# Gated cross-attention with a mixture of experts: a norm's power ahead of a weight residue on GpSimd, and two moves on TensorE and ScalarE

## The chip, the cores and the metric

The kernel runs on one core of a Trainium2 chip. The metric is the device time of one execution in microseconds. A core has TensorE (PE in the profile, with its weight loads as PEld), VectorE (DVE), ScalarE (ACT), GpSimd (POOL) and SyncE (SP), which here only issues transfers. Each engine works through its own instruction list in order, and waits on semaphores that the others raise.

## The reference

There are 2 batches of 512 tokens with 128 features, and a context of 77 rows for each batch.

```
x = x + tanh(g_xattn) * softmax((LN(x) Wq + bq)(ctx Wk + bk)^T * 128**-0.5) (ctx Wv + bv)
s = LN(x) gate_w^T                           # 8 experts, the best 2 are kept, softmax over the 2
x = x + tanh(g_ffn) * sum_e p_e * (silu(h1_e) * h2_e) w3_e^T,   h12_e = LN(x) w12_e^T
```

LN is a layer norm without weights. The hidden size of an expert is 256. All experts are computed for all tokens, and each is weighted with its probability, which is zero for six of eight.

## The kernel before, in words

A batch is four tiles of 128 tokens. The attention works token tile by token tile: scores `sim`, their negated maximum `top` on VectorE, the exponentials `e_row` with their sum on ScalarE, a transpose on TensorE into `ps_e`, a copy to `e_col` on ScalarE, and the attended rows `ps_o` on TensorE (`attend`). VectorE adds them to x (`residual_tile`, L498), takes the statistics (`part_stats`, `variances`), GpSimd raises the variance to the power -0.5 (`power`, L276, tensor `rstd`), VectorE normalises (`normalise_half`, L508, tensor `x2_n`, x_n in the rows), TensorE transposes, and ScalarE and VectorE split the result into a rounded part `x2_hi` (L345) and its rest `x2_lo` (L514). Batch 0 does this in two halves of two tiles, each with a power of its own: `power(2)` and `power(3)`; `power(4)` is that of batch 1.

The experts are cut into 16 halves of 128 hidden features, so 32 steps for two batches. A weight w is likewise `w_hi` (a rounded copy by ScalarE, `w_high`, L327) and `w_lo` (the rest by GpSimd, `w_low`, L281). A step multiplies three pairs for each of h1 and h2 (`up`, six passes of 512 columns), then goes through `silu` on ScalarE (L408), `glu` and `hid` on VectorE (L562, L572), `hid_hi` on ScalarE (L414) and `hid_lo` on GpSimd (L287), and eight steps later into `down` (L790 to L794), three passes more. Steps 0 and 1 of `up` are cut into half columns and laid among the transposes of batch 0.

The gate's scores of batch 0 are not made from the normalised x. They are the last 8 columns of the attended rows, times the inverse sum, plus the products of x with the centred gate weights: these are the eight small matmuls L841 into `ps_xg`, which ScalarE copies to `xg` (L388), and VectorE joins the two in `score_0` (L502). `ps_xg` is the bank PBb, and the first two transposes of x_n use that bank too. `score_0(0)` reads the bank H1b and `score_0(1)` the bank H2a, both of which the first `up` passes overwrite.

The attention of batch 1 is laid among the second half of batch 0 and the first steps: its exponentials run on ScalarE (`exps(1, i)`) before the switch to the table of silu (L401). `keep_warm` is a matmul of zeros into a bank that is free.

Everything is one list for each engine, written by hand. The weights come in five transfers, of 2, 2, 4, 4 and 4 expert halves.

Of the kernel before, what the change touches and what calls it, by code (L numbers as in the profile page):

```python
# [11 lines left out]
P = 128  # L12
B = 2
T = 4
# [3 lines left out]
E = 8  # L18
HALVES = 2 * E
# [55 lines left out]
def build(nc, x, params_a, params_q, params_b, weights, out, scratch_0, scratch):  # L75
# [3 lines left out]
    with ExitStack() as ctx:  # L79
# [176 lines left out]
        def _(pool):  # L256
# [17 lines left out]
            def power(k, batch, which_tiles):  # L274
                pool.wait_ge(s_var, k + 1)
                pool.tensor_tensor(out=rstd[:, batch, which_tiles], in0=var_eps[:, batch, which_tiles],  # L276
                                   in1=minus_half[:, which_tiles], op=ALU.pow).then_inc(s_rstd, 1)

            def w_low(h):
                pool.wait_ge(s_whi, h + 1)  # L280
                pool.tensor_tensor(out=w_lo[:, h], in0=w_raw[:, h], in1=w_hi[:, h], op=ALU.subtract).then_inc(s_wlo, 1)  # L281
# [13 lines left out]
            power(0, 0, slice(0, T))  # L295
            power(1, 1, slice(0, T))
            w_low(0)
            w_low(1)
            pool.wait_ge(s_gates, 1)
            pool.tensor_scalar(half_gate[:, 0:1], gates[:, 1:2], 0.5, None, ALU.mult).then_inc(s_gp, 1)  # L300
            pool.tensor_scalar(half_gate[:, 1:2], gates[:, 1:2], -0.5, None, ALU.mult).then_inc(s_gp, 1)
            power(2, 2, HALF_TILES[0])
            power(3, 2, HALF_TILES[1])
            pool.wait_ge(s_xn, T)
            for h in range(2, 11):
# [13 lines left out]
        def _(act):  # L319
# [9 lines left out]
            def x_columns(b):  # L329
                act.wait_ge(s_xt, b + 1)  # L330
                act.activation(x_col[:, b], ps_x[b][:], ACT.Copy).then_inc(s_xc, 1)

            def exps(b, i, tops):
                act.wait_ge(s_top, tops)
                act.activation(e_row[:, b, i], sim[:, b, i], ACT.Exp, bias=top[:, b, i:i + 1],
                               accum_out=e_sum[:, b, i:i + 1]).then_inc(s_exp, 1)
# [47 lines left out]
            exp_columns(0, 1, 1, 1)  # L384
            exps(0, 2, 3)
            exps(0, 3, 4)
            act.wait_ge(s_xgps, 1)
            act.activation(xg[:].rearrange("p i e -> p (i e)"), ps_xg[:, 0:T * E], ACT.Copy).then_inc(s_xg, 1)  # L388
            exp_columns(0, 2, 2, 2)
            x_columns(1)  # L390
            w_high(1)
            for h in range(2, 5):
                w_high(h)
            x2_high(0, 0, HALF_COLS[0])
            exps(1, 0, T + 1)
            exps(1, 1, T + 1)
            w_high(5)
            x2_high(0, 1, HALF_COLS[1])
            exps(1, 2, T + 2)
            exps(1, 3, T + 2)  # L400
            act.activation(table_load[:], minus_half[:], ACT.Silu)  # L401
            exp_columns(1, 3, 0, T)

# [12 lines left out]
            for s in range(STEPS):  # L416
# [3 lines left out]
                        bring(g)  # L420
                if s == 0:
                    gap(0)
                if 6 + s < HALVES:
                    w_high(6 + s)
                if s == 3:
                    prob_columns(0)
                if s == 4:
# [28 lines left out]
        def _(dve):  # L456
# [163 lines left out]
            variances(B, HALF_TILES[0])  # L620
            dve.wait_ge(s_exp, T)
            inverses(0, HALF_TILES[1])
            dve.wait_ge(s_o, 2)
            dve.wait_ge(s_xg, 1)
            score_0(0)
            score_0(1)
            all_noted()
            dve.wait_ge(s_o, 3)
            residual_tile(0, 2)
# [1 line left out]
            all_noted()  # L631
            part_stats(B, 2, x2[:, 0, 2])
            normalise_half(0)
            part_stats(B, 3, x2[:, 0, 3])
            variances(B, HALF_TILES[1])
            score_0(2)
            score_0(3)
            x2_low(0, 0, HALF_COLS[0])
            normalise_half(1)
            dve.wait_ge(s_rstd, 2)  # L640
# [67 lines left out]
        def _(pe):  # L708
# [121 lines left out]
            def exp_transpose_0(i):  # L830
                pe.wait_ge(s_exp, i + 1)
                return exp_transpose(0, i)

            exp_transpose_0(0).then_inc(s_et, 1)
            exp_transpose_0(1).then_inc(s_et, 1)
            pe.wait_ge(s_v, 1)
            for i in range(2):
                pe.wait_ge(s_ec, i + 1)
                attend(0, i).then_inc(s_o, 1)
            for i in range(T):  # L840
                last = pe.matmul(ps_xg[:, i * E:(i + 1) * E], x_col[:, 0, i * P:(i + 1) * P], gate_c, start=True, stop=True)  # L841
            last.then_inc(s_xgps, 1)
            exp_transpose_0(2)
            exp_transpose_0(3).then_inc(s_et, 1)
            x_transposes(1)
            pe.wait_ge(s_ec, 3)
            attend(0, 2)
            attend(0, 3).then_inc(s_o, 1)
            keep_warm(1, PB[0])
            pe.wait_ge(s_xc, 2)  # L850
            for i in range(T):
                last = score(1, i)
            last.then_inc(s_sim, 1)
            x2_transpose(0, 0)
            x2_transpose(0, 1).then_inc(s_x2t, 1)

            first, second = HALF_COLS
            pe.wait_ge(s_wlo, 1)
            pe.wait_ge(s_xhi, 1)
            pe.wait_ge(s_sc0, 2)  # L860
            for part in range(2):
                up_part(0, part, False, x2_hi, first, start=True)
                up_part(0, part, True, x2_hi, first)
            pe.wait_ge(s_wlo, 2)
            pe.wait_ge(s_sc0, 4)
            for part in range(2):
                up_part(1, part, False, x2_hi, first, start=True)
                up_part(1, part, True, x2_hi, first)
            x2_transpose(0, 2)
# [17 lines left out]
            for s in range(STEPS):  # L887
                if s >= 2:
                    up(s)
                if s == 1:  # L890
                    pe.wait_ge(s_exp, 2 * T)
                    for i in range(T):
                        last = exp_transpose(1, i)
                    last.then_inc(s_et, 1)
                if s == 2:
                    pe.wait_ge(s_ec, 4)
                    for i in range(T):
                        last = attend(1, i)
                    last.then_inc(s_o, 1)
# [72 lines left out]
```

## Time and profile before

| | us |
|---|---|
| median of 3 runs | 99.56 (99.28 to 100.4) |
| profiled execution, its own time | 99.7 |
| span of its trace | 97.9 |
| TensorE busy | 88.9 (91%) |
| TensorE weight loads busy | 71.6 (73%) |
| ScalarE busy | 65.1 (67%) |
| VectorE busy | 64.2 (66%) |
| GpSimd busy | 64.1 (65%) |
| mean granted TensorE clock | 0.983 of full |

Busy shares are averages over stages with different limits. The span falls into the attention and the first steps, in which every engine waits for others, a long stretch of steps, and a short end. The page's line of 40 slices shows where an engine has gaps; the chain of waits, followed back from the last instruction, says which work set the end.

### The profile page before, as it was taken

What the parts mean: (1) busy time and instruction counts of PE and PEld (TensorE: products, weight loads), DVE (VectorE), ACT (ScalarE), POOL (GpSimd) and SP (SyncE); (2) the same over time, 40 slices, a digit from 0 to 9 for tenths busy, and PEclk for the clock granted to TensorE, in tenths of its full rate; (3) what the DMA queues carried; (4) which work ended last, traced back from release to release, by engine and by line L of the source; (5) the groups of instructions that cost most, each with busy time, mean ns of one, the idle gap of its engine ahead of it and who ended that gap; (6) DMA issues with size and microseconds to landing.
All of it is one profiled execution on the core that took longest, in us unless ns stands there. A gap on an engine that the chain in (4) does not pass through costs nothing.

```text
span 97.9 us, 1494 instructions
## 1 busy us (share of the span) xinstructions
PE 88.9 (91%) x427; PEld 71.6 (73%) x427; DVE 64.2 (66%) x185; ACT 65.1 (67%) x144; POOL 64.1 (65%) x69
## 2 busy tenths in 40 slices
PE   5998972988999998999999999999999999999970
PEld 4586861976767756778888878888888888888950
DVE  2289746654689997557569846476866799677031
ACT  5057691249999789968459766278899669882120
POOL 6857154791298099999994656409978598998000
PEclk9999998599999999999999999999999999999999
DMA  2959990000000283000000000798000020000002
GB/s 41 254 196 271 417 422 18 0 7 0 0 0 7 92 314 133 0 0 0 0 0 7 0 0 10 179 343 338 0 0 7 0 86 24 0 0 0 0 13 94
DMA packets 2776, 8.01 MB, mean 82 GB/s; under 512 B 320, under 2 KB 960, under 8 KB 2768
## 3 DMA queue, kind: packets, MB, share of 16 engines
q1 hardware_dynamic: 2624, 7.77, 23.1%
q10 hardware_dynamic: 144, 0.15, 0.5%
q8 instruction: 3, 0.05, 0.2%
q14 instruction: 5, 0.04, 0.1%
HBM read 7.36 MB, written 0.56 MB: 81 GB/s over the span
## 4 chain that ended last, share of the span: by engine, by line
PE 61%; DVE 11%; ACT 10%; POOL 6%; DMA 5%; issue 4%; SPq 1%; ACTq 0%; DVEq 0%; POOLq 0%
PE H1a L757 9%; PE H2a L757 8%; PE H1b L757 8%; PE H2b L757 8%; DMA x_in<-x 5%; PE Ya L790 4%; PE Ya L794 4%; PE Ya L792 4%; PE Yb L790 3%; PE Yb L794 3%; PE Yb L792 3%; POOL rstd L276 2%; ACT w_hi L327 2%; POOL w_lo L281 2%; DVE glu L562 2%
## 5 line engine op out<-in xcount | busy, mean ns | idle before, releaser
L287 POOL TENSOR_TENSOR hid_lo<-hid,hid_hi 128x512 fp32r<-128x512 f32 x31 | 39.7, 1301 | 10.8 <-ACT hid_hi L414 10.8
L281 POOL TENSOR_TENSOR w_lo<-w_raw,w_hi 128x384 fp32r<-128x384 f32 x16 | 16.0, 1019 | 8.3 <-ACT w_hi L327 7.4
L414 ACT ACTIVATE hid_hi<-hid 128x512 fp32r<-128x512 f32 x32 | 19.4, 623 | 2.1 <-DVE hid L572 2.1
L562 DVE TENSOR_TENSOR glu<-silu,H2a 128x512 f32<-128x512 f32 x16 | 11.0, 688 | 12.1 <-ACT silu L408 9.6
L562 DVE TENSOR_TENSOR glu<-silu,H2b 128x512 f32<-128x512 f32 x15 | 10.3, 686 | 4.6 <-ACT silu L408 3.8
L408 ACT ACTIVATE silu<-H1b 128x512 f32<-128x512 f32 x15 | 8.9, 594 | 6.6 <-PE H1b L757 6.6
L408 ACT ACTIVATE silu<-H1a 128x512 f32<-128x512 f32 x16 | 9.5, 592 | 4.9 <-PE H1a L757 4.8
L572 DVE TENSOR_TENSOR hid<-glu,PBa 128x512 f32<-128x512 f32 x16 | 10.9, 682 | 0.4 <-ACT PBa L367 0.3
L572 DVE TENSOR_TENSOR hid<-glu,PBb 128x512 f32<-128x512 f32 x16 | 10.6, 681 | 0.1
L276 POOL TENSOR_TENSOR rstd<-var_eps,minus_half 128x4 f32<-128x4 f32 (+1 forms) x5 | 4.5, 901 | 5.7 <-DVE var_eps L481 5.7
L757 PE MATMUL H1a<-x_hi,w_hi 128*128 128x512 f32 (+1 forms) x17 | 7.2, 426 | 1.0 <-issue 0.5
L327 ACT ACTIVATE w_hi<-w_raw 128x384 fp32r<-128x384 f32 x16 | 8.0, 517 | 0.0
L790 PE MATMUL Ya<-hid_hi,w_hi 128*128 128x512 f32 x16 | 6.6, 414 | 0.4 <-POOL hid_lo L287 0.4
L757 PE MATMUL H1a<-x_lo,w_hi 128*128 128x512 f32 (+1 forms) x17 | 6.7, 394 | 0.0
L757 PE MATMUL H1b<-x_hi,w_hi 128*128 128x512 f32 (+1 forms) x16 | 6.4, 403 | 0.2 <-DVE glu L562 0.2
L757 PE MATMUL H2a<-x_hi,w_hi 128*128 128x512 f32 (+1 forms) x17 | 6.6, 388 | 0.0
L757 PE MATMUL H1a<-x_hi,w_lo 128*128 128x512 f32 (+1 forms) x17 | 6.6, 388 | 0.0
L757 PE MATMUL H2a<-x_hi,w_lo 128*128 128x512 f32 (+1 forms) x17 | 6.6, 387 | 0.0
L757 PE MATMUL H2a<-x_lo,w_hi 128*128 128x512 f32 (+1 forms) x17 | 6.5, 380 | 0.0
L794 PE MATMUL Ya<-hid_hi,w_lo 128*128 128x512 f32 x16 | 6.3, 393 | 0.0
L792 PE MATMUL Ya<-hid_lo,w_hi 128*128 128x512 f32 x16 | 6.2, 390 | 0.0
L757 PE MATMUL H2b<-x_hi,w_hi 128*128 128x512 f32 (+1 forms) x16 | 6.2, 388 | 0.0
(220 smaller groups left out, 210.9 us busy)
## 6 DMA issues: line engine op xcount, KB each, us to landing
spread_b<-scratch SPq DMA_DIRECT2D x5, 512.0 KB, 4.8
w_raw<-weights SPq DMA_DIRECT2D x3, 768.0 KB, 6.2
w_raw<-weights SPq DMA_DIRECT2D x2, 384.0 KB, 4.1
spread_b<-scratch SPq DMA_DIRECT2D x1, 768.0 KB, 5.6
x_in<-x SPq DMA_DIRECT2D x2, 256.0 KB, 3.9
out<-x_n SPq DMA_DIRECT2D x1, 256.0 KB, 2.0
out<-x_n SPq DMA_DIRECT2D x2, 128.0 KB, 1.7
par_a<-params_a ACTq DMA_DIRECT2D x1, 142.0 KB, 3.4
```

The source lines that it names most:

```text
L276: pool.tensor_tensor(out=rstd[:, batch, which_tiles], in0=var_eps[:, batch, which_tiles], in1=minus_half[:, which_tiles], op=ALU.pow).then ...
L281: pool.tensor_tensor(out=w_lo[:, h], in0=w_raw[:, h], in1=w_hi[:, h], op=ALU.subtract).then_inc(s_wlo, 1)
L287: pool.tensor_tensor(out=hid_lo[:, s % RING], in0=hid[:, s % SHORT], in1=hid_hi[:, s % RING], op=ALU.subtract).then_inc(s_hlo, 1)
L327: act.activation(w_hi[:, h], w_raw[:, h], ACT.Copy).then_inc(s_whi, 1)
L408: act.activation(silu[:, s % SHORT], H1[bank_of(s)][:], ACT.Silu).then_inc(s_silu, 1)
L414: act.activation(hid_hi[:, s % RING], hid[:, s % SHORT], ACT.Copy).then_inc(s_hhi, 1)
L562: dve.tensor_tensor(glu[:, s % RING], silu[:, s % SHORT], H2[bank_of(s)][:], ALU.mult).then_inc(s_glu, 1)
L572: dve.tensor_tensor(hid[:, s % SHORT], glu[:, s % RING], PB[s // 2 % 2][:], ALU.mult).then_inc(s_hid, 1)
L757: return pe.matmul(bank_[:, cols], weights_, x_part[:, b, cols], start=start, stop=stop, skip_group_check=True)
L790: pe.matmul(bank_[:, cols], w_hi[:, h, w3], hid_hi[:, s % RING, cols], start=first, stop=False, skip_group_check=True)
L792: pe.matmul(bank_[:, cols], w_hi[:, h, w3], hid_lo[:, s % RING, cols], start=False, stop=False, skip_group_check=True)
L794: return pe.matmul(bank_[:, cols], w_lo[:, h, w3], hid_hi[:, s % RING, cols], start=False, stop=True, skip_group_check=True)
```

## The change

On GpSimd the second `w_low` now stands between the powers of the two halves instead of ahead of both:

```order
-L281 TENSOR_TENSOR w_lo<-w_raw,w_hi 128x384 x2
+L281 TENSOR_TENSOR w_lo<-w_raw,w_hi 128x384
+L299 TENSOR_SCALAR half_gate<-gates 128x1
 L300 TENSOR_SCALAR half_gate<-gates 128x1
-L301 TENSOR_SCALAR half_gate<-gates 128x1
-L276 TENSOR_TENSOR rstd<-var_eps,minus_half 128x2 x2
+L276 TENSOR_TENSOR rstd<-var_eps,minus_half 128x2
+L281 TENSOR_TENSOR w_lo<-w_raw,w_hi 128x384
+L276 TENSOR_TENSOR rstd<-var_eps,minus_half 128x2
```

The first half's power moves ahead of one `w_low`; the second half's power keeps both ahead of it.

On ScalarE, from the copy of the third and fourth tiles' `e_col` to the switch of tables:

```order
-L388 ACTIVATE xg<-PBb 128x32
 L341 ACTIVATE e_col<-PBa 77x256
+L327 ACTIVATE w_hi<-w_raw 128x384
 L331 ACTIVATE x_col<-Yb 128x512
-L327 ACTIVATE w_hi<-w_raw 128x384 x4
+L391 ACTIVATE xg<-PBb 128x32
+L327 ACTIVATE w_hi<-w_raw 128x384 x3
 L345 ACTIVATE x_hi<-PBb 128x256
-L335 ACTIVATE e_row,e_sum<-sim,top 128x77 x2
-L327 ACTIVATE w_hi<-w_raw 128x384
 L345 ACTIVATE x_hi<-PBa 128x256
-L335 ACTIVATE e_row,e_sum<-sim,top 128x77 x2
+L335 ACTIVATE e_row,e_sum<-sim,top 128x77 x4
```

The `x_hi` of the second half now stands ahead of all four exponentials of batch 1, and the sixth `w_hi` has left this place for the loop of steps, where every later `w_hi` now comes one step later. The copy `xg` stands behind `x_col`.

On TensorE, from behind the two matmuls into `ps_v` to the attended tiles 2 and 3, before:

```order
L725 MATMUL PBa<-id_gate,e_row 77x128 [waits exp_ready]
L725 MATMUL H1a<-id_gate,e_row 77x128 [waits exp_ready]
L730 MATMUL H1b<-v_row,e_col 128x136 [waits exp_columns_ready,v_ready]
L730 MATMUL H2a<-v_row,e_col 128x136 [waits exp_columns_ready]
L841 MATMUL PBb<-id_gate,x_col 128x8 x4
L725 MATMUL PBa<-id_gate,e_row 77x128 [waits exp_ready] x2
```

and now:

```order
L708 MATMUL Yb<-zeros_r 128x512 x2
L721 MATMUL PBa<-id_gate,e_row 77x128
L721 MATMUL H1a<-id_gate,e_row 77x128
L708 MATMUL Yb<-zeros_r 128x512
L726 MATMUL H1b<-v_row,e_col 128x136
L726 MATMUL H2a<-v_row,e_col 128x136
L721 MATMUL PBa<-id_gate,e_row 77x128 x2
L713 MATMUL Yb<-id_gate,x_in 128x128 x4
L726 MATMUL Ya<-v_row,e_col 128x136
L726 MATMUL H2b<-v_row,e_col 128x136
L845 MATMUL PBb<-id_gate,x_col 128x8 x4
```

The gate products (PBb) have moved behind the attended tiles, and three passes of zeros are new. Further on, the transposes of batch 1's exponentials have moved from before `up(2)` to behind it. On VectorE the first two `score_0` have moved from ahead of the residual of tiles 2 and 3 to behind the first two x_n.

```diff
--- before.py
+++ after.py
@@ -295,11 +295,11 @@
             power(0, 0, slice(0, T))
             power(1, 1, slice(0, T))
             w_low(0)
-            w_low(1)
             pool.wait_ge(s_gates, 1)
             pool.tensor_scalar(half_gate[:, 0:1], gates[:, 1:2], 0.5, None, ALU.mult).then_inc(s_gp, 1)
             pool.tensor_scalar(half_gate[:, 1:2], gates[:, 1:2], -0.5, None, ALU.mult).then_inc(s_gp, 1)
             power(2, 2, HALF_TILES[0])
+            w_low(1)
             power(3, 2, HALF_TILES[1])
             pool.wait_ge(s_xn, T)
             for h in range(2, 11):
@@ -384,20 +384,17 @@
             exp_columns(0, 1, 1, 1)
             exps(0, 2, 3)
             exps(0, 3, 4)
+            exp_columns(0, 2, 2, 2)
+            w_high(1)
+            x_columns(1)
             act.wait_ge(s_xgps, 1)
             act.activation(xg[:].rearrange("p i e -> p (i e)"), ps_xg[:, 0:T * E], ACT.Copy).then_inc(s_xg, 1)
-            exp_columns(0, 2, 2, 2)
-            x_columns(1)
-            w_high(1)
             for h in range(2, 5):
                 w_high(h)
             x2_high(0, 0, HALF_COLS[0])
-            exps(1, 0, T + 1)
-            exps(1, 1, T + 1)
-            w_high(5)
             x2_high(0, 1, HALF_COLS[1])
-            exps(1, 2, T + 2)
-            exps(1, 3, T + 2)
+            for i in range(T):
+                exps(1, i, T + 1 + i // 2)
             act.activation(table_load[:], minus_half[:], ACT.Silu)
             exp_columns(1, 3, 0, T)
 
@@ -420,8 +417,8 @@
                         bring(g)
                 if s == 0:
                     gap(0)
-                if 6 + s < HALVES:
-                    w_high(6 + s)
+                if 5 + s < HALVES:
+                    w_high(5 + s)
                 if s == 3:
                     prob_columns(0)
                 if s == 4:
@@ -620,10 +617,6 @@
             variances(B, HALF_TILES[0])
             dve.wait_ge(s_exp, T)
             inverses(0, HALF_TILES[1])
-            dve.wait_ge(s_o, 2)
-            dve.wait_ge(s_xg, 1)
-            score_0(0)
-            score_0(1)
             all_noted()
             dve.wait_ge(s_o, 3)
             residual_tile(0, 2)
@@ -631,10 +624,13 @@
             all_noted()
             part_stats(B, 2, x2[:, 0, 2])
             normalise_half(0)
+            dve.wait_ge(s_xg, 1)
+            score_0(1)
+            score_0(0)
             part_stats(B, 3, x2[:, 0, 3])
             variances(B, HALF_TILES[1])
+            score_0(3)
             score_0(2)
-            score_0(3)
             x2_low(0, 0, HALF_COLS[0])
             normalise_half(1)
             dve.wait_ge(s_rstd, 2)
@@ -831,39 +827,44 @@
                 pe.wait_ge(s_exp, i + 1)
                 return exp_transpose(0, i)
 
+            keep_warm(2, Y[1])
             exp_transpose_0(0).then_inc(s_et, 1)
             exp_transpose_0(1).then_inc(s_et, 1)
+            keep_warm(1, Y[1])
             pe.wait_ge(s_v, 1)
             for i in range(2):
                 pe.wait_ge(s_ec, i + 1)
                 attend(0, i).then_inc(s_o, 1)
-            for i in range(T):
-                last = pe.matmul(ps_xg[:, i * E:(i + 1) * E], x_col[:, 0, i * P:(i + 1) * P], gate_c, start=True, stop=True)
-            last.then_inc(s_xgps, 1)
             exp_transpose_0(2)
             exp_transpose_0(3).then_inc(s_et, 1)
             x_transposes(1)
             pe.wait_ge(s_ec, 3)
             attend(0, 2)
             attend(0, 3).then_inc(s_o, 1)
+            for i in range(T):
+                last = pe.matmul(ps_xg[:, i * E:(i + 1) * E], x_col[:, 0, i * P:(i + 1) * P], gate_c, start=True, stop=True)
+            last.then_inc(s_xgps, 1)
             keep_warm(1, PB[0])
             pe.wait_ge(s_xc, 2)
             for i in range(T):
                 last = score(1, i)
             last.then_inc(s_sim, 1)
+            pe.wait_ge(s_xg, 1)
             x2_transpose(0, 0)
             x2_transpose(0, 1).then_inc(s_x2t, 1)
 
             first, second = HALF_COLS
             pe.wait_ge(s_wlo, 1)
             pe.wait_ge(s_xhi, 1)
-            pe.wait_ge(s_sc0, 2)
             for part in range(2):
+                if part:
+                    pe.wait_ge(s_sc0, 2)
                 up_part(0, part, False, x2_hi, first, start=True)
                 up_part(0, part, True, x2_hi, first)
             pe.wait_ge(s_wlo, 2)
-            pe.wait_ge(s_sc0, 4)
             for part in range(2):
+                if part:
+                    pe.wait_ge(s_sc0, 3)
                 up_part(1, part, False, x2_hi, first, start=True)
                 up_part(1, part, True, x2_hi, first)
             x2_transpose(0, 2)
@@ -887,12 +888,11 @@
             for s in range(STEPS):
                 if s >= 2:
                     up(s)
-                if s == 1:
+                if s == 2:
                     pe.wait_ge(s_exp, 2 * T)
                     for i in range(T):
                         last = exp_transpose(1, i)
                     last.then_inc(s_et, 1)
-                if s == 2:
                     pe.wait_ge(s_ec, 4)
                     for i in range(T):
                         last = attend(1, i)
```

## Rows read from the trace of the kernel before

**Rows 1.** The page's 40 slices of 2.45 us: granted clock in tenths, transfer rate

```profile
PEclk9999998599999999999999999999999999999999
...
GB/s 41 254 196 271 417 422 18 0 7 0 0 0 7 92 314 133 0 0 0 0 0 7 0 0 10 179 343 338 0 0 7 0 86 24 0 0 0 0 13 94
```

**Rows 2.** The windows of the long stretch: length, busy us of each engine, clock, transfers

```profile
37.30:90.90 53.60, 53.53 (x242) 43.59 (x243) 37.44 (x73) 39.55 (x77) 42.08 (x35) 1.00 0.14 47
```

**Rows 3.** The chain of waits, in order of time: start us, us, what

```profile
14.83 0.69 POOL rstd L276
...
21.80 0.79 ACT e_row L335 x4
...
34.06 1.01 POOL rstd L276
...
36.06 1.26 POOL hid_lo L287
...
37.37 0.51 PE Ya L790
...
38.34 0.69 PE H1a L757 x3
```

**Rows 4.** The timeline, 10 to 17 us: start us, us, engine, instruction, idle before

```profile
10.64 0.96 PE L841 MATMUL PBb<-id_gate,x_col 128*128 128x8 f32 x8
...
10.75 0.19 ACT L335 ACTIVATION_READ_ACCUMULATOR e_row<-sim,top 128x1 f32 x1
...
11.46 0.42 PE L725 MATMUL PBa<-id_gate,e_row 128*77 128x128 f32 x2
...
11.95 0.16 DVE L481 TENSOR_TENSOR var_eps<-moments,eps 128x2 f32<-128x2 f32 x1
...
13.15 1.01 PE L721 MATMUL Yb<-a_col,x_col 128*128 128x77 f32 x8
...
13.19 0.35 DVE L498 SCALAR_TENSOR_TENSOR x<-Ya,e_inv,x_in 128x128 f32<-128x128 f32 x1 [0.74 <-PE H2b L730]
...
14.79 0.73 POOL L276 TENSOR_TENSOR rstd<-var_eps,minus_half 128x2 f32<-128x2 f32 x1
...
15.55 0.61 DVE L508 SCALAR_TENSOR_TENSOR x_n<-x,moments,rstd 128x128 f32<-128x128 f32 x2 [1.43 <-POOL rstd L276]
...
16.59 0.38 ACT L345 ACTIVATE x_hi<-PBb 128x256 fp32r<-128x256 f32 x1 [1.99 <-PE PBb L734]
```

**Rows 5.** The timeline, 16.9 to 25 us

```profile
16.93 0.70 POOL L276 TENSOR_TENSOR rstd<-var_eps,minus_half 128x2 f32<-128x2 f32 x1 [1.41 <-DVE var_eps L481]
...
20.19 0.36 ACT L345 ACTIVATE x_hi<-PBa 128x256 fp32r<-128x256 f32 x1
...
20.58 0.42 DVE L514 TENSOR_TENSOR x_lo<-PBa,x_hi 128x256 fp32r<-128x256 f32 x1 [1.54 <-ACT x_hi L345]
...
20.60 0.38 PE L757 MATMUL H1a<-x_hi,w_hi 128*128 128x256 f32 x1 [0.38 <-ACT x_hi L345]
...
22.61 1.28 ACT L401 ACT_TABLE_LOAD   x1
...
22.64 0.66 PE L725 MATMUL Yb<-id_gate,e_row 128*77 128x128 f32 x4 [0.37 <-ACT e_row L335]
...
24.50 0.58 ACT L408 ACTIVATE silu<-H1a 128x512 f32<-128x512 f32 x1
```

**Rows 6.** The timeline of GpSimd and VectorE about 36 us

```profile
36.01 1.31 POOL L287 TENSOR_TENSOR hid_lo<-hid,hid_hi 128x512 fp32r<-128x512 f32 x1
...
36.97 0.36 DVE L680 SCALAR_TENSOR_TENSOR shift_n<-moments,rstd 128x4 f32<-128x4 f32 x1
```

**Rows 7.** The windows of the slow clock, columns as in rows 2

```profile
16.50:19.75 3.25, 2.73 (x13) 2.71 (x13) 2.26 (x11) 1.06 (x5) 2.09 (x3) 0.50 0.00 0
```

**Rows 8.** The timeline of ScalarE and GpSimd, 42 to 45 us

```profile
42.58 0.62 ACT L414 ACTIVATE hid_hi<-hid 128x512 fp32r<-128x512 f32 x1
...
43.95 1.03 POOL L281 TENSOR_TENSOR w_lo<-w_raw,w_hi 128x384 fp32r<-128x384 f32 x1
```

## The prediction

> **What bounds the kernel now.** I read the slices first, then the windows, then the chain, then the timeline of the stretch in which the edits lie. All moments are us from the start of the span. From 37.3 to 90.9 TensorE is busy 53.53 of 53.60 us [rows 2]. Nothing in that stretch or behind it is edited, so the change can only move the moment at which it begins. The chain says what begins it: the first `down` pass at 37.37, released by `hid_lo(0)` of GpSimd at 36.06, behind batch 1's power at 34.06 [rows 3]. Further back it runs through the exponentials of batch 1 at 21.80 and the power of batch 0's first half at 14.83 [rows 3]. From the switch of tables at 22.61 on, with the first silu at 24.50 [rows 5], ScalarE, VectorE and GpSimd hand work to one another with hardly a gap up to 37.37. All weights have landed early in the seventh slice, at about 15 us: the rate falls from 422 to 18 GB/s there and then to nothing until the step loop [rows 1]. So no transfer fixes a later moment. **The question is when the first silu starts**; what it gains arrives at 37.37 if the steps behind it keep their spacing.
>
> **Tiles 2 and 3, TensorE.** The sum of the fourth tile's exponentials is read by 10.75 + 0.19 = 10.94, but the transposes stand behind the eight gate passes (10.64, 0.96) and start at 11.46, the second some 0.11 later [rows 4]. Now the second starts at about 10.99, which is 0.58 earlier. Copy, attended rows and residual follow at their old distances, so the residual moves from 13.19 [rows 4] to 12.61. The two passes of zeros fill 8.8 to 9.25, ahead of a transpose that waited for ScalarE until 9.27, and the third fits before the first attended rows; each is 0.23 (a third of 0.69 [rows 3]). I cost them at nothing; if that cover were missing they would cost 0.1 or so.
>
> **The first half's power.** Its input is ready at 11.95 + 0.16 = 12.11, yet the power starts at 14.79 [rows 4], because `w_lo(1)` with its own wait for `w_hi(1)` is ahead. Now it starts at 12.20 and ends at 12.9. `w_hi(1)` stands ahead of `x_col` on ScalarE and is done at 12.2, so `w_lo(1)` runs from 12.86 to 13.86 (1.03 for one [rows 8], starts overlapping by 0.05).
>
> **The first x_n.** VectorE has the two residuals and one statistics pass from 12.61 on and reaches x_n at 13.5, against 15.55 [rows 4]. Here the change sets a new collision. x_n reads two tensors of SBUF, x and rstd, and `w_lo(1)` is then running on GpSimd. The nearest row is `shift_n`: 128x4 took 0.36 on VectorE, starting at 36.97 while `hid_lo` held GpSimd from 36.01 for 1.31 [rows 6], where another small operation on two SBUF tensors took 0.16 (var_eps [rows 4]), with GpSimd idle. It ended with GpSimd's operation. So I let x_n wait until 13.86, a loss of 0.36; the bounds are nothing and 0.36. The Trainium skill (SBUF — State Buffer, "SBUF: two separate sides") says that GpSimd and a VectorE operation with two SBUF inputs take one shared port pair, that it is an exclusive lock held for the whole instruction, and that the loser blocks fully. By that rule the loss is the 0.36; without it, it would be nothing; the `shift_n` row agrees with the rule.
>
> From x_n to x_hi is 16.59 - 15.55 = 1.04 [rows 4], so x_hi starts at 14.90. The other two inputs allow that: TensorE has now attended rows at 12.12, eight gate passes to 13.2, a pass of zeros, eight score passes (1.01 [rows 4], 0.86 from start to start) and is free at 14.4, about when x_n is ready; ScalarE has `xg` at 13.4, its new wait, then three `w_hi` of 0.41 each and is free at 14.8. TensorE's new wait for `xg`, whose bank the transposes overwrite, ends at 13.6 and costs nothing. The three queues meet within 0.5 us here. **x_hi of half 0: 16.59 to 14.90.**
>
> **The second half.** The second power came 16.93 - 15.55 = 1.38 behind x_n [rows 4, 5]; two `score_0` of 0.14 each are now ahead of it on VectorE, so it starts at 13.86 + 1.38 + 0.27 = 15.51, its x_n 0.73 later at 16.24 (the power's 0.70 [rows 5] and a wait), and x_hi at 16.24 + 1.04 = 17.28. Before, x_hi of the second half started only at 20.19 [rows 5], behind a TensorE that was at half clock and two exponentials and a `w_hi` of ScalarE. That gap of 2.9 us is the main effect. TensorE's eight half-column passes start at 15.4 and are over at 16.3 at full clock (three whole passes are 0.69 [rows 3], so eight halves are 0.92), ahead of the transposes.
>
> **To the first silu.** TensorE starts its twelve half passes at 17.7 instead of 20.60 [rows 5], and is through at 19.2 (1.38 and 0.1 of start); then comes `up(2)`, 1.38 and 0.1, to 20.65, and only then the four transposes of the exponentials, with about 0.65 to the copy: 21.3. On ScalarE, x_lo moves from 20.58 to 17.70, the last exponentials keep 1.22 behind it (21.80 - 20.58 [rows 3, 5]) and start at 18.92, and 2.22 later, the table load of 1.28 [rows 5] included, the copy could start at 21.14. TensorE is later by 0.16 and sets it. So `up(2)`, moved ahead, costs 0.16 here and would cost nothing otherwise, as its work has to be done anyway. The copy takes 0.48 to the first silu: 21.8 against 24.50. **Gain 2.7.**
>
> **The rest.** `w_hi` of halves 5 to 15 come one step later. GpSimd needs `w_hi(15)` for its `w_lo` at 43.95; in its new place, ahead of the `hid_hi` at 42.58, it is done at 43.09 [rows 8]: 0.86 to spare, by my reading of the list the least of the eleven. The loop's ScalarE work per step is unchanged except for step 10, where it gains one copy of 0.41 and had over 0.7 idle behind it. I cost the lag at nothing; the cover is that slack, and without it the lag costs up to 0.41 once. What I expect of the clock: it was at half from 16.5 to 19.75 [rows 7], after TensorE had stood still from the end of the scores at 14.16 [rows 4] until x_n came at 15.55. Now its longest stop in that region is about 0.5, so I let the clock stay full, and the sum above already holds that.
>
> The sum: profiled 99.7 - 2.7 = 97.0; the median shown is 0.14 below the profiled execution, so 96.9.
>
> **The rivals.**
> A, **no block of x_n** (0.08): x_n at 13.5, everything behind it 0.36 earlier, 99.56 - 3.06 = 96.5. For it: only one row shows the block. Against it: that row is clear.
> B, **the slow clock stays or comes elsewhere ahead of 24 us** (0.17). For it: TensorE still has stops of 0.3 to 0.7 us between 14.6 and 22, and transposes and small scores fill it thinly. If 3.25 us of half clock fall on 15.4 to 18.65, x_hi of half 1 comes 0.6 later and the gain is 2.0; on 18 to 21.2, where TensorE sets the first silu, twelve half passes and `up(2)` stretch by 1.6 and the gain is 1.1. Time 97.6 to 98.5, middle 98.0. The Trainium skill (TensorE: Matmul & The Clock Gate, "Part 1: The HAM clock gate") says that the throttled state is the default, that activity releases it, and that the monitor runs freely and is not aligned with the kernel. By that rule the same list can meet the fall in one run and not in the next, which is why B has a chance at all; that the fall came behind the long stop in the trace agrees.
> C, **the gain is lost before 37.37** (0.07): the steps from 24.50 on are bounded by something else, for example the residual of batch 1 or `hid_lo(0)`, and TensorE begins its long stretch where it did. Then 99.3, within 1%. Against it: that stretch of the chain goes back to silu(0) almost without a gap.
> D, **the lag of w_hi becomes the bound, slower** (0.05): GpSimd is busy almost all the time from 36 on and alternates `w_lo` and `hid_lo`; if ScalarE delivers each of `w_hi(11)` to `w_hi(15)` late, each stop holds `hid_lo` and with it `down`. It has 0.86 to 1.3 of slack, so each of the five must be later by more than 0.86 + (2.7 / 5) = 1.4 before the kernel is slower at all; at 1.7, by 1.5 us: 101.1.
>
> The remaining 0.63 is the forecast. **Its time is 96.9**, with 96.3 to 97.5 for its own errors of some tenths at each handover. The range is 96.2 to 98.4: it holds the forecast, A and most of B. One per cent, about 1 us, is what a measurement can tell from no change. Faster by over 1%: forecast, A and B but for its upper end, 0.87. Within: C and the rest of B, 0.08. Slower: D, 0.05.
>
> **What the changed profile would show.** The first half's power at about 12.2 and x_n at 13.9, with VectorE idle or x_n's first instruction long until `w_lo(1)` ends (13.5 if A). PEclk 9 throughout the seventh and eighth slices (B if not). x_hi of the halves at 14.9 and 17.3, the copy of `e_col` of batch 1 behind TensorE's transposes, first silu at 21.8, `hid_lo(0)` at 33.3, first `down` at 34.7, no new idle time of GpSimd for ScalarE's `w_hi`. The prediction is wrong if the first silu comes later than 23 or the first `down` does not follow it by about 12.9.

## The result, and the profile after

The changed kernel takes 96.5 us (median of 4 runs, 96.42 to 96.62), against 99.77 us for the kernel before beside it (4 runs, 99.28 to 100.4). The ratio is 0.967, with a 95% interval of 0.961 to 0.973. The profiled execution takes 96.62 us, its trace spans 94.8 us, and the mean granted clock of TensorE is 0.997 of full. Here and below a median counts every execution, while a ratio leaves out those over 1.5% above the kernel's fastest; some runs have a few of these.

The page of the changed kernel: the busy line of TensorE and the clock of the 40 slices, now of 2.37 us, to be read against [rows 1].

```profile
span 94.8 us, 1499 instructions
...
PE 87.9 (93%) x430; PEld 70.4 (74%) x430; DVE 64.3 (68%) x185; ACT 65.3 (69%) x144; POOL 64.1 (68%) x69
...
PEclk9999999999999999999999999999999999999998
```

The slices 7 and 8, at 8 and 5 tenths before, are full. The other engines' busy times have hardly moved: less standing still, not less work. The chain of waits of the changed kernel, answering [rows 3]:

```profile
13.39 1.23 ACT w_hi L327 x3
14.62 0.36 ACT x_hi L345
...
20.46 0.45 PE Yb L721 x4
20.93 0.59 ACT e_col L341
...
30.99 1.01 POOL rstd L276
...
32.99 1.26 POOL hid_lo L287
...
34.29 0.50 PE Ya L786
```

The first `down` moved from 37.37 to 34.29, by 3.08. The first silu moved from 24.50 [rows 5] to 21.43 (next block), by 3.07. So what was won before the first silu reached TensorE's long stretch unchanged, and the span (97.9 to 94.8) by 3.1. Of this, 0.16 isn't the change's: x lands 4.33 us after its issue here and 4.49 before, and everything up to the attention shifts with it. Below, "on the old axis" means 0.16 added to a moment of the changed kernel.

The changed stretch on the timeline, against [rows 4] and [rows 5]:

```profile
12.04 0.73 POOL L276 TENSOR_TENSOR rstd<-var_eps,minus_half 128x2 f32<-128x2 f32 x1 [1.64 <-DVE var_eps L478]
12.47 0.35 DVE L495 SCALAR_TENSOR_TENSOR x<-Ya,e_inv,x_in 128x128 f32<-128x128 f32 x1 [0.44 <-PE H2b L726]
12.74 1.01 POOL L281 TENSOR_TENSOR w_lo<-w_raw,w_hi 128x384 fp32r<-128x384 f32 x1
13.29 1.34 ACT L327 ACTIVATE w_hi<-w_raw 128x384 fp32r<-128x384 f32 x3
13.32 0.83 DVE L505 SCALAR_TENSOR_TENSOR x_n<-x,moments,rstd 128x128 f32<-128x128 f32 x2
...
14.59 0.38 ACT L345 ACTIVATE x_hi<-PBb 128x256 fp32r<-128x256 f32 x1
...
15.93 0.61 DVE L505 SCALAR_TENSOR_TENSOR x_n<-x,moments,rstd 128x128 f32<-128x128 f32 x2 [0.22 <-POOL rstd L276]
...
16.96 0.39 ACT L345 ACTIVATE x_hi<-PBa 128x256 fp32r<-128x256 f32 x1 [1.98 <-PE PBa L730]
...
20.93 0.59 ACT L341 ACTIVATE e_col<-Yb 77x512 f32<-77x512 f32 x1
21.43 0.58 ACT L405 ACTIVATE silu<-H1a 128x512 f32<-128x512 f32 x1
```

The power no longer waits for `w_lo(1)`, and the first x_n starts 2.2 us earlier. Its pair takes 0.83 instead of 0.61 while `w_lo(1)` runs beside it; the second pair, with GpSimd idle, takes 0.61. The second x_hi is 3.2 us earlier and follows its transposes. The first x_hi starts as ScalarE's three `w_hi` end, at about 14.6, and the chain above runs through these and not through x_n: three queues arrive there together.

### The profile page after: what moved, and what is told of

It reads as the page before. It is cut to its first block, busy times and chain, and to the rows that moved or that the text cites. A ratio compares the mean times of both kernels' runs of the same rounds, so it can differ in the third digit from the quotient of the medians.

```text
span 94.8 us, 1499 instructions
## 1 busy us (share of the span) xinstructions
PE 87.9 (93%) x430; PEld 70.4 (74%) x430; DVE 64.3 (68%) x185; ACT 65.3 (69%) x144; POOL 64.1 (68%) x69
## 4 chain that ended last, share of the span: by engine, by line
PE 72%; ACT 7%; DVE 7%; DMA 5%; POOL 3%; issue 2%; SPq 1%; ACTq 0%; DVEq 0%
PE H1a L753 10%; PE H2a L753 9%; PE H1b L753 9%; PE H2b L753 9%; DMA x_in<-x 5%; PE Ya L786 5%; PE Ya L790 4%; PE Ya L788 4%; PE Yb L786 3%; PE Yb L790 3%; PE Yb L788 3%; ACT w_hi L327 3%; DVE glu L559 2%; ACT silu L405 2%; DVE stats L471 2%
```

## Experiments

The theory to be tested: the first silu sets the end one for one; three handovers set the first silu (GpSimd's power, the place of the gate products, the place of the second x_hi on ScalarE); the clock matters only where TensorE is what x_hi waits for. The main rival was that the recovered clock, and not the order, brought the gain. The changed kernel was not timed again beside the later runs, so a difference of one or two tenths between their medians and its 96.5 shows nothing by itself. Where such a difference matters, it is read from the profiled executions, as the time to the first silu from the start of GpSimd's `power(1)`. That power stands behind the landing of x, and ahead of everything that an edit moves; it starts at 8.18 in the kernel before and at 8.02 in the changed one. So the moment at which x landed drops out. The changed kernel needs 13.41 from there to its first silu.

### One part undone at a time

GpSimd's order back:

```diff
             w_low(0)
+            w_low(1)
...
             power(2, 2, HALF_TILES[0])
-            w_low(1)
```

> The changed kernel with GpSimd's order of the kernel before: w_lo(1) ahead of the first half's power. Theory (each handover moves the first silu one for one): w_lo(1) waits for w_hi(1) until 12.0, ends at 13.05, the two half_gate and the power follow to 14.15, so the first x_n starts at 14.2 without a collision instead of ending its first tile at 13.8, and silu and the end come about 0.6 us later: 97.1. Rival (the slow clock comes back): TensorE's stop before the first x_n transpose grows to about 1.1 us and a stretch of half clock appears: 98 to 98.5.

Measured: 97.32 us (5 runs, 97.1 to 98.96), ratio to the kernel before 0.975 (0.967 to 0.982). The three runs with a clock of 0.997 and above took 97.1, 97.1 and 97.3; the profiled one, with 0.982, took 97.86. So giving the order up costs 0.6 to 0.8, as worked out, and the rival is partly true as well: in two of the five executions (0.982 and 0.961) the half clock is back. The timeline of that profiled execution:

```profile
11.90 1.00 POOL L281 TENSOR_TENSOR w_lo<-w_raw,w_hi 128x384 fp32r<-128x384 f32 x1 [2.06 <-ACT w_hi L327]
13.24 0.73 POOL L276 TENSOR_TENSOR rstd<-var_eps,minus_half 128x2 f32<-128x2 f32 x1
14.01 0.61 DVE L505 SCALAR_TENSOR_TENSOR x_n<-x,moments,rstd 128x128 f32<-128x128 f32 x2 [0.76 <-POOL rstd L276]
...
17.87 0.38 ACT L345 ACTIVATE x_hi<-PBa 128x256 fp32r<-128x256 f32 x1 [2.45 <-PE PBa L730]
...
22.75 0.58 ACT L405 ACTIVATE silu<-H1a 128x512 f32<-128x512 f32 x1
```

`w_lo(1)` starts at 11.90 and not at 13.44 as in the kernel before, and the power at 13.24 and not at 14.79. Of these 1.55, x's earlier landing in this execution is 0.32 (`power(1)` starts at 7.86 against 8.18). The other 1.23, of the 2.59 that the power had to gain, come although GpSimd has its old order, because the changed lists deliver `w_hi(1)` earlier. By the rows of ScalarE about 0.55 of it is `e_col` (11.04 against 11.92), which no longer stands behind the gate products and their copy, and about 0.75 is `w_hi(1)` standing ahead of `x_col`. Run e3 below, which puts the gate products back, bears the first out: its `w_hi(1)` starts at 11.80 against 11.48 in the changed kernel, 0.55 later with x's landing taken out. No run has the second move alone.

ScalarE's order of the kernel before, in which the second x_hi stands late, behind two exponentials and a `w_hi` (and the `w_hi` of the loop come a step earlier again):

```diff
+            exps(1, 0, T + 1)
+            exps(1, 1, T + 1)
+            w_high(5)
             x2_high(0, 1, HALF_COLS[1])
-            for i in range(T):
-                exps(1, i, T + 1 + i // 2)
+            exps(1, 2, T + 2)
+            exps(1, 3, T + 2)
...
```

> The changed kernel with ScalarE's late order of the kernel before: exps(1,0), exps(1,1) and w_hi(5) ahead of the second half's x_hi. Theory: x_hi of half 1 starts at 18.55 instead of 16.96 and the first silu and the end come 1.6 us later: 98.1. Rival A (the clock falls as well in TensorE's stop from 17.3 to 19): 99 or more. Rival B (x_hi is not what sets the last exponentials): under 0.3 us, 96.8 at most.

Measured: 98.1 us (4 runs, 97.96 to 98.28), ratio 0.985 (0.979 to 0.991), 1.6 more than the changed kernel's median and the number worked out; the two profiled executions lie 1.34 apart. Its timeline:

```profile
17.23 0.36 ACT L335 ACTIVATE e_row<-sim,top 128x77 f32<-128x77 f32 x1 [2.34 <-DVE top L490]
...
18.35 0.36 ACT L345 ACTIVATE x_hi<-PBa 128x256 fp32r<-128x256 f32 x1
...
22.80 0.58 ACT L408 ACTIVATE silu<-H1a 128x512 f32<-128x512 f32 x1
```

x_hi queues behind the exponentials, 1.39 later than in the changed kernel, and the silu is 1.37 later, or 1.46 with x's landing taken out (14.87 from `power(1)` against 13.41); the rest up to the medians' 1.6 is not placed. The clock stayed at 0.993 or above in all four runs although TensorE now stands still from 17.4 to 18.7, so rival A fell.

The gate products and their copy back ahead of the transposes of tiles 2 and 3 (shown are the new places; they are gone from the old ones):

```diff
                 attend(0, i).then_inc(s_o, 1)
+            for i in range(T):
+                last = pe.matmul(ps_xg[:, i * E:(i + 1) * E], x_col[:, 0, i * P:(i + 1) * P], gate_c, start=True, stop=True)
+            last.then_inc(s_xgps, 1)
             exp_transpose_0(2)
...
+            act.wait_ge(s_xgps, 1)
+            act.activation(xg[:].rearrange("p i e -> p (i e)"), ps_xg[:, 0:T * E], ACT.Copy).then_inc(s_xg, 1)
             exp_columns(0, 2, 2, 2)
```

> The changed kernel with x's gate products and their copy in the places of the kernel before, ahead of the transposes of tiles 2 and 3. Theory: the residual of tile 2 comes 0.58 later, but x_n then finds GpSimd free and takes 0.61 instead of 0.83 for its two tiles, so 0.36 arrives at the first silu and the end: 96.9. Rival (TensorE and ScalarE, free only at 14.4 and 14.5 in the changed kernel, set x_hi, and are relieved here): no difference, 96.5.

Measured: 96.87 us (4 runs, 96.58 to 97.69), against an expected 96.9; but the runs range over 1.1 us and the one profiled, 96.58, is as fast as the changed kernel. The trace says why it is: x landed 0.23 earlier in it (`power(1)` starts at 7.79 against 8.02). Its silu, at 21.52, comes 13.73 behind `power(1)`, 0.32 more than in the changed kernel, close to the 0.36 worked out. So the rival, no difference, fails in the profiled execution, though the medians alone would not decide it. The collision is gone as well: x_n starts at 13.65, just behind `w_lo(1)`, and takes 0.60.

```profile
12.51 1.01 POOL L281 TENSOR_TENSOR w_lo<-w_raw,w_hi 128x384 fp32r<-128x384 f32 x1
13.65 0.60 DVE L505 SCALAR_TENSOR_TENSOR x_n<-x,moments,rstd 128x128 f32<-128x128 f32 x2
14.66 0.38 ACT L345 ACTIVATE x_hi<-PBb 128x256 fp32r<-128x256 f32 x1 [0.63 <-PE PBb L730]
...
21.52 0.58 ACT L405 ACTIVATE silu<-H1a 128x512 f32<-128x512 f32 x1
```

Without the zeros:

```diff
-            keep_warm(2, Y[1])
...
-            keep_warm(1, Y[1])
```

> The changed kernel without the three new passes of zeros. Theory: they lie in stops and the clock doesn't need them: 96.5, clock near 1.0. Rival (they are what keeps the clock at full around 16 us): a stretch of half clock, 97.5 to 98.5.

Measured: 96.42 us (4 runs, 96.14 to 96.56), clock 0.996 to 1.0. The passes of zeros do nothing here, neither cost nor gain: the silu comes 13.40 behind `power(1)`, against 13.41 with them.

### One part alone, on the kernel before

GpSimd's order alone:

```diff
             w_low(0)
-            w_low(1)
...
             power(2, 2, HALF_TILES[0])
+            w_low(1)
```

> The kernel before with GpSimd's new order alone. Theory: the first half's power starts at 12.2; w_lo(1) now runs 13.44 to 14.44 beside it and holds x_n, which starts at 14.1 at the earliest and can't end its first tile before 14.5, so everything to the second x_hi comes 1.1 us earlier, and ScalarE's order keeps that distance: 98.6 to 98.8 against 99.8. Rival (the slow clock sets the time of the kernel before and stays): no more than 0.3 us: 99.5.

Measured: 98.7 us (10 runs, 98.07 to 99.44), ratio 0.988 (0.9835 to 0.9927): 0.9 us gained. The four runs with a clock of 0.995 or above took 98.07 to 98.41, a gain of 1.2 to 1.5; three at 0.947 took 98.64 to 98.79, two at 0.980 98.77 and 98.94, and one at 0.941 99.44. The profiled one is of the three at 0.947. Its clock is at half in four slices, from 12 to 22 us, and its first silu still comes 0.9 earlier than before (0.12 of it is x's landing):

```profile
PEclk9999955559999999999999999999999999999999
...
23.59 0.58 ACT L408 ACTIVATE silu<-H1a 128x512 f32<-128x512 f32 x1
```

ScalarE's changed order alone, in which the exponentials stand late, behind the second x_hi: the opposite of the second edit above, on the kernel before, with the transposes of batch 1's exponentials behind `up(2)`. (The texts on record call this one "the late ScalarE order", and use "late order" for the opposite one in the second edit.)

```diff
-            exps(1, 0, T + 1)
-            exps(1, 1, T + 1)
-            w_high(5)
             x2_high(0, 1, HALF_COLS[1])
+            for i in range(T):
+                exps(1, i, T + 1 + i // 2)
...
```

> The kernel before with the late ScalarE order alone (second x_hi ahead of all four exponentials of batch 1, w_hi(5) and the later ones a step later, and the transposes of these exponentials behind up(2)). Theory: at half clock TensorE delivers the second half's transposes only at 19.5, so x_hi moves from 20.19 to 19.6 and the first silu by 0.4: 99.4. Rival (the order is worth its full 1.6 us by itself): 98.2.

Measured: 99.65 us (10 runs), ratio 0.9995 (0.9947 to 1.0043). The median hides two groups: 99.1 to 99.3 in the five runs with a clock of 0.982, 100.0 to 100.3 in the five with 0.942 to 0.948. The kernel before beside it, with 0.983, took 99.41 to 99.79, so the first group gains about 0.35, near the 0.4 expected. The second is no faster than the kernel before at 0.945 to 0.948, which took 99.38 to 100.72. The order that is worth 1.6 us in the changed kernel is worth at most 0.4 by itself. The two arrival times in the kernel before say why: TensorE's transposes end at 19.54, only 0.65 ahead of the x_hi at 20.19 [rows 5], which stands behind ScalarE's exponentials and this `w_hi`.

```profile
18.91 0.63 PE L734 MATMUL PBa<-id_gate,x_n 128*128 128x128 f32 x2
...
19.77 0.51 ACT L327 ACTIVATE w_hi<-w_raw 128x384 fp32r<-128x384 f32 x1
```

With ScalarE's order alone, in the profiled execution (0.982), x_hi waits for TensorE's transposes, which are at half clock:

```profile
17.40 0.61 DVE L505 SCALAR_TENSOR_TENSOR x_n<-x,moments,rstd 128x128 f32<-128x128 f32 x2
...
19.41 0.38 ACT L345 ACTIVATE x_hi<-PBa 128x256 fp32r<-128x256 f32 x1 [2.61 <-PE PBa L731]
```

From x_n to x_hi it is 2.01 here and 1.03 in the changed kernel.

Full clock alone, by passes of zeros in TensorE's stop:

```diff
             last.then_inc(s_sim, 1)
+            keep_warm(6, PB[0])
             x2_transpose(0, 0)
```

> The kernel before with six passes of zeros behind the scores of batch 1, in TensorE's stop from 14.2 to 15.5, and nothing else. Theory: the clock stays full, but the second x_hi waits for ScalarE's exponentials and not for TensorE, so the time is unchanged: 99.6 to 99.8. Rival (the half clock was on the path): 98 to 98.6.

Measured: 99.69 us (11 runs), ratio 0.999 (0.995 to 1.0025). Six of the runs have a clock of 1.0 and take 99.32 to 99.71 (median 99.5), as the kernel before beside them with 0.983 does (99.41 to 99.79, median 99.48). So the recovered clock by itself is worth nothing, and the rival that it brought the gain falls. That the second x_hi still queues behind the exponentials on ScalarE is inferred from the rows above: none of the six was profiled. The zeros have a price of their own: four runs, with clocks of 0.948 and 0.966, take 101.1 to 101.3. In the profiled one of these the six passes take 2.70, and from x_n to x_hi it is 2.41 where the kernel before has 1.04.

Both together:

> The kernel before with the late ScalarE order and the six passes of zeros together. Theory: with the clock full the second half's transposes are done at 18.7, x_hi starts there instead of at 20.19, and the first silu comes 1.4 us earlier: 98.3, more than the two alone added up (0.4 and 0). Rival (the parts are independent): 99.4, the sum of the two.

Measured: 98.2 us in each of the three runs with a clock of 0.995 to 1.0 (98.20 to 98.24), which is the 98.3 worked out; 100.0 to 101.1 in the three with 0.948 to 0.965; median of all six 99.13, ratio 0.985 (0.974 to 0.995). At full clock the two parts give 1.4 us together against the 99.58 of the kernel before; by itself the clock gave nothing and the order at most 0.4. They need each other. (The three runs at full clock were not profiled; their time alone says this.) The windows of the profiled execution, one of the latter three, show where its half clock lay (columns as in [rows 2]):

```profile
12.00:13.50 1.50, 1.50 (x9) 1.48 (x7) 0.12 (x1) 1.03 (x3) 0.00 (x0) 0.50 1.03 430
...
15.00:16.50 1.50, 1.50 (x6) 1.32 (x6) 0.45 (x2) 0.10 (x1) 1.02 (x3) 0.50 0.02 5
...
18.00:20.00 2.00, 1.48 (x12) 1.27 (x11) 1.17 (x5) 0.39 (x1) 0.27 (x2) 1.00 0.00 0
```

The parts do not simply add up. At full clock GpSimd's order alone gives 1.2 to 1.5 and the other two together 1.4, so 2.6 to 2.9 of the change's 3.1. No run has just these three. The rest is left for the places of the gate products (0.3 by e3), of `w_hi(1)` and of the `score_0`; how it is shared among them isn't shown.

### The collision, and what is left to gain

`w_lo(1)` cut, so that GpSimd is free sooner:

```diff
             power(2, 2, HALF_TILES[0])
-            w_low(1)
+            pool.wait_ge(s_whi, 2)
+            pool.tensor_tensor(out=w_lo[:, 1, 0:2 * P], in0=w_raw[:, 1, 0:2 * P], in1=w_hi[:, 1, 0:2 * P],
+                               op=ALU.subtract).then_inc(s_wlo, 1)
             power(3, 2, HALF_TILES[1])
             pool.wait_ge(s_xn, T)
+            pool.tensor_tensor(out=w_lo[:, 1, 2 * P:], in0=w_raw[:, 1, 2 * P:], in1=w_hi[:, 1, 2 * P:], op=ALU.subtract)
```

> The changed kernel with w_lo(1) cut in two: its first 256 columns between the powers, the last 128, which only down(1) reads, behind the second half's x_n. Theory (x_n waits for GpSimd's running instruction): GpSimd is free at about 13.44 instead of 13.75, so the first pair of x_n takes 0.65 to 0.7 instead of 0.83 and silu and the end come 0.1 to 0.2 earlier: 96.35. Rival (the 0.83 has another cause, such as the two scalar operands): the pair still takes 0.83 and the time is 96.5.

Measured: 96.29 us (6 runs; five from 96.21 to 96.44, one of 97.33 at a clock of 0.982). The timeline:

```profile
12.71 0.73 POOL L303 TENSOR_TENSOR w_lo<-w_raw,w_hi 128x256 fp32r<-128x256 f32 x1
13.30 0.60 DVE L508 SCALAR_TENSOR_TENSOR x_n<-x,moments,rstd 128x128 f32<-128x128 f32 x2
...
15.66 0.61 DVE L508 SCALAR_TENSOR_TENSOR x_n<-x,moments,rstd 128x128 f32<-128x128 f32 x2 [0.22 <-POOL rstd L276]
...
21.18 0.58 ACT L408 ACTIVATE silu<-H1a 128x512 f32<-128x512 f32 x1
```

The pair is back at 0.60 and the silu is 0.25 earlier than in the changed kernel, 0.03 of it x's landing. The other 0.22 is what x_n lost to GpSimd. x_n starts 0.14 ahead of the recorded end of GpSimd's instruction and is not held at all. So the record ends later than the hold does. In the changed kernel the record says 13.75, x_n stood at 13.32 and lost 0.22, so it was let go at about 13.54.

x_n with one SBUF tensor:

```diff
-                    dve.scalar_tensor_tensor(out=x2_n[:, 0, i], in0=x2[:, 0, i], scalar=moments[:, B, i, 0:1],
-                                             in1=rstd[:, B, i:i + 1].broadcast_to([P, D]), op0=ALU.subtract,
-                                             op1=ALU.mult).then_inc(s_xn, 1)
+                    dve.tensor_scalar(x2_n[:, 0, i], x2[:, 0, i], moments[:, B, i, 0:1], rstd[:, B, i:i + 1],
+                                      ALU.subtract, ALU.mult).then_inc(s_xn, 1)
```

> The changed kernel with batch 0's x_n as a tensor_scalar (subtract the mean, multiply by rstd, both as scalars for a partition), so that one SBUF tensor is read instead of two. Theory: the second SBUF tensor is what collides; the pair takes at most 0.61 while w_lo(1) runs, all behind it is 0.2 earlier: 96.3. Rival (a tensor_scalar of fp32 runs in a mode that needs GpSimd's port as well): the pair is short only when GpSimd is idle, the first still ends behind w_lo(1): 96.4 to 96.5.

Measured: 96.53 us (6 runs, 96.47 to 96.76), no gain that the medians show. The timeline:

```profile
12.73 1.00 POOL L281 TENSOR_TENSOR w_lo<-w_raw,w_hi 128x384 fp32r<-128x384 f32 x1
...
13.33 0.75 DVE L505 TENSOR_SCALAR x_n<-x,moments,rstd 128x128 f32<-128x128 f32 x2
...
15.85 0.60 DVE L505 TENSOR_SCALAR x_n<-x,moments,rstd 128x128 f32<-128x128 f32 x2 [0.22 <-POOL rstd L276]
```

The pair takes 0.75 beside GpSimd and 0.60 without: the other form of the instruction is held too, by 0.15, and is no faster by itself. The silu comes 13.33 behind `power(1)`, 0.08 less than in the changed kernel, which is the 0.83 less the 0.75. My theory that the second tensor is what collides falls. The rival, a mode that needs GpSimd's port, fits but isn't shown: this form still reads the mean and rstd from SBUF, and no run tells the two apart.

The transposes of batch 1's exponentials ahead of `up(2)`:

```diff
-                if s == 2:
+                if s == 1:
                     pe.wait_ge(s_exp, 2 * T)
                     for i in range(T):
                         last = exp_transpose(1, i)
                     last.then_inc(s_et, 1)
+                if s == 2:
                     pe.wait_ge(s_ec, 4)
```

> The changed kernel with the transposes of batch 1's exponentials back ahead of up(2), all else as changed. Theory: they wait until 19.4 and are then done by 19.9, so the copy of e_col is bound by the table load at 20.8 instead of by TensorE at 20.93: 0.12 earlier, 96.4. Rival (TensorE's stop of 0.4 us is paid later by up(2)): 0.2 to 0.4 later, 96.8.

Measured: 96.45 us (6 runs). Four at full clock take 96.29 to 96.54, two at 0.982 take 97.0. The expected 0.12 is of the size of the difference, but not separated from nothing; the profiled execution is one of the two at 0.982 and can't tell.

All three:

> The three edits together: w_lo(1) cut, x_n as tensor_scalar, transposes ahead of up(2). Theory: what each gives adds up to 0.3 to 0.4, since none covers another: 96.1 to 96.2. Rival (ScalarE's w_hi up to 14.6 sets the first x_hi, and the table load the first silu): 96.4.

Measured: 96.16 us (6 runs, 96.08 to 96.25), ratio 0.963 (0.959 to 0.9675). All six runs lie under all four of the changed kernel, though the intervals of the two ratios overlap. It is the fastest version run, by 0.3 us against the changed kernel and by 0.1 against e9. The silu comes 13.03 behind `power(1)`, 0.38 less than in the changed kernel: 0.22 of this was there in e9, and 0.16 is the transposes' place, since the pair of x_n takes 0.59 here and 0.60 in e9. The copy of `e_col` now starts behind the table load:

```profile
19.09 1.28 ACT L401 ACT_TABLE_LOAD   x1
20.50 0.58 ACT L344 ACTIVATE e_col<-Yb 77x512 f32<-77x512 f32 x1
20.98 0.58 ACT L408 ACTIVATE silu<-H1a 128x512 f32<-128x512 f32 x1
```

## Why the prediction held, and where its terms missed

| step | worked out | measured, old axis |
|---|---|---|
| first half's power | 12.20 | 12.20 |
| first residual of tiles 2, 3 | 12.61 | 12.63 |
| first pair of x_n, loss to GpSimd | 0.36 | 0.22 |
| x_hi of the first half | 14.90 | 14.75 |
| second pair of x_n | 16.24 | 16.09 |
| x_hi of the second half | 17.28 | 17.12 |
| copy of e_col | 21.3 | 21.09 |
| first silu | 21.8 | 21.59 |
| first down | 34.7 | 34.45 |

Forecast 96.9, range 96.2 to 98.4; measured 96.5. The mechanism held where the time was made: one for one from the first silu to the end, TensorE setting `e_col` behind `up(2)`, no cost of the later `w_hi`. The time came out 0.4 lower than forecast. In the profiled executions that is 97.0 against 96.62: 0.16 is the earlier landing of x, which no reading of the change could give and which counts as luck, and 0.2 is the chain.

**The mis-sized term is x_n's loss to GpSimd**, taken as 0.36, measured as 0.22: 0.14 of the 0.15 to 0.25 by which all later moments came early. (The last, 34.7, was rounded to tenths.) I had taken x_n to wait until the recorded end of `w_lo(1)`. Run e9 shows that the record ends later than the hold. The `shift_n` row [rows 6] could have told it: it starts at 36.97 and lasts 0.36, so it ends at 37.33, where GpSimd's record ends (36.01 + 1.31 = 37.32). Some 0.16 of that is its own work, by the `var_eps` row that the prediction sets beside it, so it was let go before the record's end. The rule of the Trainium skill (SBUF — State Buffer, "SBUF: two separate sides"), that GpSimd and a VectorE instruction with two SBUF inputs exclude one another, agrees with 0.83 beside `w_lo(1)` against 0.60 to 0.61 without, in the changed kernel, e3 and e9. Its other clause, that a two-port mode takes the same pair, would account for the 0.75 in e10, but that the instruction runs in such a mode isn't shown: 0.60 is no faster than the form before.

For the first x_hi the shorter loss isn't the whole account. x_n's end would put it at 14.76 on the old axis, and ScalarE, which the prediction had free at 14.8, was free at about 14.75. Run e9 shows the bound: with x_n 0.2 sooner, that x_hi still starts at 14.56, at the end of ScalarE's three `w_hi`, and only the second half gains. The second half hangs on x_n by way of VectorE's statistics and the second half's power, so there the 0.14 arrives in full.

**The main term was right in size and too simply explained.** I wrote that the second x_hi was behind "a TensorE that was at half clock and two exponentials and a `w_hi`", as one gap of 2.9. Runs e5 to e8 take it apart: the clock alone gives 0, the order alone 0 to 0.4, both 1.4 at full clock, and GpSimd's order alone 0.9 (1.2 to 1.5 at full clock). The two waits lay side by side: freed of the later one, ScalarE's, x_hi only met the earlier one, TensorE's, 0.65 before it.

**Rival A** (no block) is refused by the 0.83. That the measured 96.5 is just its time is chance: the 0.16 of x's landing and the 0.14 of the shorter loss nearly make its 0.36. Nor would all have come 0.36 earlier without a block: in e9, where x_n isn't held, the first x_hi stays and the silu gains 0.22. **Rival B** (the slow clock stays) did not come in the four runs of the changed kernel, 0.997 to 1.0; but it came in one or two runs each of its near relatives (e1, e3, e9, e11: 0.961 to 0.982, about 0.6 to 1.8 us longer), so it was right to keep it. In the kernel before every one of the 43 runs timed beside the experiments has 0.983 or less. The Trainium skill (TensorE: Matmul & The Clock Gate, "Part 1: The HAM clock gate") says that the monitor runs freely; the spread of clocks between runs of one kernel agrees. **Rivals C and D** fell: the first `down` follows the first silu by 12.86 us, 12.87 before, and GpSimd's waits for `w_hi` fell from 7.4 to 4.4 us, by the list of waits. One reading was wrong there: I called 0.86 the least slack of the eleven `w_hi` and expected no new idle time of GpSimd for them, but `w_lo(10)` now waits 0.61 for its `w_hi`. It costs nothing, since batch 1's power stands behind it and waits for VectorE until 30.99 anyway:

```profile
29.08 1.03 POOL L281 TENSOR_TENSOR w_lo<-w_raw,w_hi 128x384 fp32r<-128x384 f32 x1 [0.61 <-ACT w_hi L327]
30.99 1.01 POOL L276 TENSOR_TENSOR rstd<-var_eps,minus_half 128x4 f32<-128x4 f32 x1 [0.89 <-DVE var_eps L478]
```

What stays open: why the clock falls in some runs of one order and not in others, what the moves of `w_hi(1)` and of the `score_0` are worth alone, the last 0.1 us of e2, and what exactly holds the tensor_scalar of e10.

## What to carry to other kernels

Where an instruction waits for two queues, work out both arrival times before judging an edit: removing the later wait alone gives only the distance to the earlier one, and two edits whose medians show nothing (e6, e7) gave 1.4 us together here, in the runs at full clock. Follow an early stage through every handover to the engine that is full afterwards; if the steps between keep their spacing, what is won early arrives in full. Where a VectorE instruction on SBUF operands takes longer in one place than in another, as x_n did with 0.83 against 0.60, look for a GpSimd instruction beside it, and move or cut the latter.

## What the runs showed of the hardware

- A pair of x_n takes 0.60 to 0.62 us on VectorE with GpSimd idle and 0.82 to 0.83 when it starts 0.6 us into a GpSimd instruction of 1.01 (e2, e4, changed kernel); as tensor_scalar with one SBUF tensor it takes 0.60 and 0.75 (e10).
- GpSimd's recorded end of such an instruction is about 0.2 us later than the moment at which VectorE goes on (13.75 against 13.54 in the changed kernel); a VectorE instruction that starts 0.14 ahead of the recorded end isn't held (e9).
- TensorE at half clock also occurred in stretches where it was busy all the time by the trace (12 to 16.5 in e8), and a stop of 1.4 us (17.4 to 18.8 in e2) went by with the clock at full. More passes of zeros didn't rule the half clock out, and four of the eleven executions of e7 were 1.5 to 1.8 us longer than the median of the kernel before.
